# Local attention in a six-stage transformer kernel: another order of producers and consumers, and another use of two PSUM banks

## The chip, the cores and the metric

The kernel runs on one core of one Trainium2 chip. The metric is the device time of one execution in microseconds (us). Before the change the median of 3 runs is 8380.66 us (8370.05 to 8388.55).

## What is computed

Input x is 16 sequences of 512 tokens of 128 numbers, in float32. Six stages follow one another: a mixture of experts, a causal attention, the mixture again, the local stage, a rotary attention, and the local stage again. The change lies in the attention of the local stage. That stage has two layers, and each is (cut from the reference, for one layer):

```
h = shift_token(x)                    # second half of the features one token later
q, k, v = split(h @ wqkv)             # 8 heads of 64
q, k = l2norm(q) * qs, l2norm(k) * ksc
q, k = rotary_xpos(q, k)              # t * cos + rotate_half(t) * sin, scaled by position
o = local_attention(q, k, v)          # windows of 64, each looks at itself and the one before
x = x + o @ wo
x = x + geglu(layernorm(shift_token(x)))
```

The softmax of a query is over the keys of its own window and the one before, at most 64 tokens back and none ahead.

## The kernel before, in words

Each layer of each local stage emits one attention (`LocalAttention.emit`, four times in all) and one feed-forward. An attention runs over 16 sequences. A sequence has 4 blocks of 128 tokens (t = 0..3), and a block has two units of 4 heads (k = 2t and 2t + 1). All five engines walk over the same raster: `LSLOTS` = 16 slots a sequence, 4 a block. A table of offsets says in which slot each step stands, every 4 slots for a step of a block and every 2 for a step of a unit; offsets below 0 belong to the sequence before, those from 16 on to the one after (`due`, `modulo_pipeline`):

```
STATS, APPLY, Y_T = -16, -15, -14
QK, SQUARE, COS, SIN, SQUARES, RN = -12, -12, -10, -9, -8, -7
TURN_Q, TURN_K, NORM, Q_T, K_T = -8, -7, -6, -5, -4
V, MOVE_V = -6, -5
O_T, PROJECT, ADD = 8, 9, 10
SCORE, TOP, EXP, INVERSE, P_T, TIMES_V = -1, 0, 0, 2, 4, 5
```

A slot is no barrier. It only fixes the order of the instructions on each engine; inside a slot the order is that of the code in `body`. Engines meet through semaphores, and every engine takes its instructions strictly in order.

The steps of a block: STATS and APPLY (layer 0 only: layer norm of x, on VectorE, with the power on GpSimd, L123; the result is also stored to Y, L869; layer 1 copies Y to n.out, L874). Y_T transposes the new tokens on TensorE (L1087), and ScalarE copies them to hT, one half shifted. QK makes q and k (L1097), V makes v (L1103). ScalarE squares q and k (L998), VectorE sums the squares (SQUARES, L880) and takes a maximum with 1e-24 (L882); GpSimd raises to -0.5 (RN, L800). VectorE makes the cosine products t1 (L893) and the sine products t2 (L901). GpSimd adds them for q (TURN_Q, L794), VectorE for k (TURN_K, L909), into one tile `qk`; GpSimd normalises both (NORM, L807 and L814). TensorE transposes q (Q_T, L1116) and k (K_T, L1123). ScalarE copies q's transpose; ScalarE and VectorE copy one half each of k's (L915). Then per unit: scores (band matmul L1137 and L1143), row maxima (TOP, L922), exponentials (ScalarE), reciprocal of the sums (INVERSE, L926), division on GpSimd (L820), transposes of P (L1153), copies of them (VectorE L931 for even units, ScalarE for odd), product with v (L1172). O_T copies the result, PROJECT multiplies with wo (L1183), ADD adds it to Y (L938).

PSUM has 8 banks: two for q and k, one for v, two for scores, one for P, one for the product with v, and one, `t_bank`, for four things in turn: the tokens' transposes, q's, k's, and the projection.

Of the kernel before, what the change touches and what calls it, by code (L numbers as in the profile page):

```python
# [668 lines left out]
class LocalAttention:  # L669
# [7 lines left out]
    def __init__(self, ctx, nc):  # L677
# [8 lines left out]
        self.hT_ready = sig("hT_ready", 2)  # L686
# [26 lines left out]
    def emit(self, nc, run, X, Y, W, layer):  # L713
# [5 lines left out]
        with ExitStack() as ctx:  # L719
# [125 lines left out]
            def _(v):  # L845
                if run == 0:
                    for s in (*n.of_vector, self.xs_ready, self.y_made, self.ss_ready, self.terms, self.k_turned,
                              self.kT_ready[1], self.top, self.rsum, self.pT_ready[0], self.moved):
# [28 lines left out]
                def squares(g, t):  # L877
# [26 lines left out]

                def turn_k(g, t):
# [1364 lines left out]
```

## Time and profile before

| what | us |
|---|---|
| median of 3 runs | 8380.66 |
| profiled execution | 8405.85 |
| its span | 8404.1 |
| TensorE busy | 6607.1 (79%) |
| VectorE busy | 5307.2 (63%) |
| ScalarE busy | 3803.0 (45%) |
| GpSimd busy | 3093.0 (37%) |
| mean granted clock of TensorE | 0.897 |

The profile is of one execution; its span lies between the first and the last instruction, and the execution's own time is 1.75 us longer. Busy shares are means over six stages with different limits, so a stage has to be read from its own windows. PE is TensorE, DVE is VectorE, ACT is ScalarE, POOL is GpSimd and SP the queue of transfers. In a timeline a row is one instruction, or several alike in a row (x4); in square brackets stands how long the engine sat idle before it, and what released it. The granted clock is a share of 2.4 GHz; 0.5 is the lower of its two levels, 1.2 GHz.

### The profile page before, as it was taken

The numbers are of one execution on the slowest core, as the hardware profiler recorded it, in microseconds if no ns is written. First come the engines' busy times: TensorE is split into PE (matmuls) and PEld (weight loads), VectorE is DVE, ScalarE is ACT, GpSimd is POOL, SyncE is SP. The second block draws the span as 40 slices with busy tenths as digits, with TensorE's granted clock in tenths as the row PEclk, the third lists the DMA queues.
The fourth block names the chain that finished last, engine by engine and source line by source line (L and its number), as shares of the span: only waits on it lengthen the run. The fifth ranks groups of instructions, "written<-read, shape, count | busy, mean of one in ns | idle before, by whom it ended". The sixth has DMA issues, their size and how long they took to land. (4 is left out here: it accounts for less than half of the span.)

```text
span 8404.1 us, 149648 instructions
## 1 busy us (share of the span) xinstructions
PE 6607.1 (79%) x43200; PEld 3756.6 (45%) x43200; DVE 5307.2 (63%) x11741; ACT 3803.0 (45%) x9576; POOL 3093.0 (37%) x3308
## 2 busy tenths in 40 slices
PE   7896777777688967777788777888886777778887
PEld 4554344444355535554455532222223555445554
DVE  4555777777455567775677665666665777567765
ACT  2222555555322235553455524555554555345552
POOL 0001243434200046662566621111114666347660
PEclk9998777777899989999999986888888999999999
DMA  1000111111000010001000012112211000000001
GB/s 34 1 0 13 48 44 43 43 45 40 14 1 0 1 35 18 17 17 23 17 20 19 19 26 50 41 44 51 50 35 34 18 18 18 22 18 20 20 19 40
DMA packets 166339, 217.88 MB, mean 26 GB/s; under 512 B 82911, under 2 KB 127658, under 8 KB 160554
## 3 DMA queue, kind: packets, MB, share of 16 engines
q1 hardware_dynamic: 163882, 210.16, 10.4%
q8 instruction: 214, 3.51, 0.2%
q14 instruction: 323, 2.65, 0.1%
q10 hardware_dynamic: 1920, 1.57, 0.1%
HBM read 96.86 MB, written 37.75 MB: 16 GB/s over the span
## 5 line engine op out<-in xcount | busy, mean ns | idle before, releaser
L1025 ACT ACTIVATE loc_probs_s<-loc_s,loc_tops 128x128 f32<-128x128 f32 x2048 | 732.2, 364 | 927.5 <-DVE loc_tops L922 617.9
L1579 DVE TENSOR_REDUCE rotary_tops<-rotary_a 128x1 f32<-128x512 f32 x1024 | 656.7, 685 | 398.9 <-PE rotary_a L1867 396.9
L922 DVE TENSOR_REDUCE loc_tops<-loc_s 128x4 f32<-128x512 f32 x512 | 354.1, 692 | 864.8 <-PE loc_s L1143 864.7
L820 POOL TENSOR_TENSOR loc_probs_s<-loc_probs_s,loc_rs 128x512 f32<-128x512 f32 x512 | 536.1, 1047 | 835.0 <-DVE loc_rs L926 835.0
L800 POOL TENSOR_TENSOR loc_rn<-loc_ss,common_minus_half 128x16 f32<-128x16 f32 x256 | 746.4, 2916 | 39.9 <-DVE loc_ss L882 30.5
L1732 ACT ACTIVATE rotary_pT<-rotary_b 128x512 f32<-128x512 f32 x1024 | 548.7, 604 | 354.5 <-PE rotary_b L1897 351.9
L1579 DVE TENSOR_REDUCE causal_tops<-causal_a 128x1 f32<-128x128 f32 (+3 forms) x1024 | 468.3, 486 | 338.5 <-PE causal_a L1870 335.4
L319 ACT ACTIVATE moe_sg<-moe_g 128x512 f32<-128x512 f32 x448 | 265.0, 597 | 782.6 <-PE moe_u L365 782.2
L259 DVE TENSOR_TENSOR moe_h<-moe_sg,moe_u 128x512 f32<-128x512 f32 x448 | 304.7, 686 | 473.2 <-ACT moe_sg L319 446.3
L1867 PE MATMUL rotary_a<-rotary_k_rows,rotary_q_rows 72*128 72x512 bf16 x1024 | 446.9, 438 | 152.8 <-DMA rotary_k_rows<-rotary_k_held 99.7
L363 PE MATMUL moe_g<-moe_hTs,stage_wup 128*128 128x512 f32 (+1 forms) x896 | 494.4, 634 | 78.2 <-DVE moe_h L259 78.2
L1143 PE MATMUL loc_s<-loc_kT,loc_qT 128*64 128x256 f32 x4096 | 554.9, 395 | 0.0
L123 POOL TENSOR_TENSOR moe_norm_rstd<-moe_norm_veps,common_minus_half 128x4 f32<-128x4 f32 x32 | 32.2, 1007 | 1363.6 <-DVE moe_norm_veps L106 1363.6
L1097 PE MATMUL loc_qk<-stage_wqkv,loc_hTs 128*128 128x512 f32 x1024 | 503.3, 615 | 20.0 <-DVE loc_t L901 14.6
L1728 ACT ACTIVATE causal_pT<-causal_pT 128x512 f32<-128x512 f32 (+3 forms) x1024 | 417.1, 461 | 170.0 <-DVE causal_pT L1595 141.9
L1897 PE MATMUL rotary_b<-rotary_q_rows,rotary_k_rows 75*128 75x512 bf16 x1024 | 438.1, 430 | 64.1 <-ACT rotary_pT L1732 53.8
L1595 DVE SCALAR_TENSOR_TENSOR causal_pT<-causal_b,causal_floor 128x512 f32<-128x512 f32 (+3 forms) x1024 | 450.6, 482 | 35.4 <-issue 18.1
L365 PE MATMUL moe_u<-moe_hTs,stage_wup 128*128 128x512 f32 (+1 forms) x896 | 467.6, 604 | 0.0
L1897 PE MATMUL causal_b<-causal_q_rows,causal_k_rows 75*128 75x512 bf16 (+3 forms) x1024 | 365.9, 358 | 124.6 <-DVE causal_pT L1595 124.0
L1183 PE MATMUL loc_t<-stage_wo,loc_oT 128*128 128x128 f32 x2048 | 290.9, 285 | 199.4 <-DVE loc_kT L915 90.7
L1116 PE MATMUL loc_t<-common_ident,loc_qk_turned 128*128 128x128 f32 x1024 | 173.7, 294 | 319.8 <-POOL loc_qk_turned L807 220.1
L1867 PE MATMUL causal_a<-causal_k_rows,causal_q_rows 72*128 72x128 bf16 (+3 forms) x1024 | 356.2, 350 | 84.1 <-DMA causal_k_rows<-causal_k_held 60.6
(262 smaller groups left out, 16219.7 us busy)
## 6 DMA issues: line engine op xcount, KB each, us to landing
loc_v_early<-loc_vs SPq DMA_DIRECT2D x448, 128.0 KB, 2.2
causal_q_rows<-causal_q_held SPq DMA_DIRECT2D x48, 384.0 KB
causal_k_rows<-causal_k_held SPq DMA_DIRECT2D x48, 384.0 KB
rotary_q_rows<-rotary_q_held SPq DMA_DIRECT2D x48, 384.0 KB
rotary_k_rows<-rotary_k_held SPq DMA_DIRECT2D x48, 384.0 KB
causal_k_held<-causal_parts SPq DMA_DIRECT2D x80, 128.0 KB, 3.3
rotary_k_held<-rotary_parts SPq DMA_DIRECT2D x80, 128.0 KB, 5.3
ffn_shifted<-stage_Y SPq DMA_DIRECT2D x64, 128.0 KB
```

Source lines behind the costliest of these rows:

```text
L363: pe.matmul(gate_bank[u % 2][0:m, :], W["wup"][:, col:col + m], hT[:, par, :], start=True, stop=True)
L365: pe.matmul(up_bank[u % 2][0:m, :], W["wup"][:, col + m:col + 2 * m], hT[:, par, :], start=True, stop=True).then_inc(self.up.sem, 1)
L800: pl.tensor_tensor(rn[:, t, :], ss[:, :], W["minus_half"][:, 0:2 * LH], ALU.pow)\
L820: pl.tensor_tensor(p_, p_, rs[:, k, :].unsqueeze(2).broadcast_to([P, UH, BAND]), ALU.mult)\
L1025: act.activation(probs[:, k % 4, j, :], s_bank[k % 2][:, j * BAND:(j + 1) * BAND], ACT.Exp, bias=top[:, k, j:j + 1], accum_out=sums[:, k, ...
L1097: ins = pe.matmul(qk_bank[:, part], hT[:, par, t * P:(t + 1) * P], wqkv[:, part], start=True, stop=True)
L1143: ins = pe.matmul(by_unit_head(bank)[rows[w], 2 * i:2 * i + 2, :], qT[:, t % 2, a, rows[w]], kT[:, a, :, c:c + BAND], start=False, stop=(i ...
L1579: v.tensor_reduce(tops[:, par, b, h:h + 1], a_bank[a % 3][:, 0:keys], AX.X, ALU.max, negate=True).then_inc(self.top.sem, 1)
L1595: v.scalar_tensor_tensor(out=pT[:, c, j, i, q0:SEQ], in0=b_bank[(2 * s + i) % 3][:, q0:SEQ], scalar=0.0, in1=floor[:, j, q0:SEQ], op0=ALU. ...
L1732: act.activation(p_, b_bank[(2 * s + i) % 3][:, :], ACT.Exp).then_inc(self.probs.sem, 1)
L1867: ins = pe.matmul(bank[:, 0:keys], rep["q"][0:PAIR_ROWS, par, h, b * P:(b + 1) * P], rep["k"][0:PAIR_ROWS, par, h, 0:keys], start=True, st ...
L1897: ins = pe.matmul(b_bank[x % 3][:, q0:SEQ], rep["k"][0:ROWS, par, h, kb * P:(kb + 1) * P], rep["q"][0:ROWS, par, h, q0:SEQ], start=True, s ...
```

## The change

Six edits, all in the local attention. (1) The table of offsets: every consumer that stood in its producer's slot now stands one slot or more behind it, copies have offsets of their own (MOVE_Q, MOVE_K, MOVE_P, MOVE_Y), NORM is split in NORM_Q and NORM_K, and a block's last step is in slot 16 instead of 10. (2) In each engine's `body` the order inside a slot is another. (3) `kv_bank` replaces `v_bank`: k's transposes go there in turn with V, so that `t_bank` keeps the tokens, q's transposes and the projection. (4) The shifted half of hT is copied by VectorE instead of ScalarE. (5) Y's copy in layer 0 goes from VectorE to ScalarE (`keep_y`). (6) The maximum with 1e-24 takes a table of constants as its second input.

```
-            STATS, APPLY, Y_T = -16, -15, -14
-            QK, SQUARE, COS, SIN, SQUARES, RN = -12, -12, -10, -9, -8, -7
-            TURN_Q, TURN_K, NORM, Q_T, K_T = -8, -7, -6, -5, -4
-            V, MOVE_V = -6, -5
-            O_T, PROJECT, ADD = 8, 9, 10
-            SCORE, TOP, EXP, INVERSE, P_T, TIMES_V = -1, 0, 0, 2, 4, 5
+            STATS, APPLY, Y_T, MOVE_Y = -16, -15, -14, -13
+            QK, SQUARE, COS, SIN, SQUARES, RN = -10, -9, -9, -8, -8, -7
+            TURN_Q, TURN_K, NORM_Q, NORM_K = -6, -5, -5, -4
+            V, MOVE_V, Q_T, MOVE_Q, K_T, MOVE_K = -4, -3, -3, -2, -2, -1
+            SCORE, TOP, EXP, INVERSE, P_T, MOVE_P, TIMES_V = 1, 2, 2, 4, 6, 7, 9
+            O_T, PROJECT, ADD = 12, 15, 16
...
-                    v.tensor_scalar(ss[:, :], ss[:, :], 1e-24, None, ALU.max).then_inc(self.ss_ready.sem, 1)
+                    v.tensor_tensor(ss[:, :], ss[:, :], W["tiny"], ALU.max).then_inc(self.ss_ready.sem, 1)
...
+                def move_hT(g, par):
+                    v.wait_ge(self.yT_ps.sem, self.yT_ps.at(g, 1))
+                    v.wait_ge(self.v_ps.sem, self.v_ps.at(g, -NB))
+                    v.tensor_copy(hT[H:P, par, 1:SEQ], t_bank[H:P, 0:SEQ - 1]).then_inc(self.hT_ready[1].sem, 1)
...
+                def keep_y(g, par):
+                    act.wait_ge(n.out_ready.sem, n.out_ready.at(g, NB))
+                    copy(slot(Y, g, first), n.out[:, par, :, :]).then_inc(self.y_made.sem, 1)
...
                 def make_v(g, par, t):
-                    pe.wait_ge(self.v_ready.sem, self.v_ready.at(g, t))
+                    for ready in self.kT_ready:
+                        pe.wait_ge(ready.sem, ready.at(g, t))
...
-                def transpose_q(g, t, more):
+                def transpose_q(g, t, next_there):
                     pe.wait_ge(self.q_normed.sem, self.q_normed.at(g, t + 1))
-                    for ready in self.kT_ready:
-                        pe.wait_ge(ready.sem, ready.at(g, t))
...
+                    pe.wait_ge(self.moved.sem, self.moved.at(g, t - NB))
+                    if t == 2 and next_there:
+                        for ready in self.hT_ready:
+                            pe.wait_ge(ready.sem, ready.at(g + 1, 1))
...
                 def transpose_k(g, t):
-                    pe.wait_ge(self.qT_ready.sem, self.qT_ready.at(g, t + 1))
+                    pe.wait_ge(self.v_ready.sem, self.v_ready.at(g, t + 1))
...
-                    for ready in self.kT_ready:
-                        pe.wait_ge(ready.sem, ready.at(g, t + 4 if more else NB))
                     pe.wait_ge(self.moved.sem, self.moved.at(g, t))
+                    if t == 1 and second_there:
+                        for ready in self.hT_ready:
+                            pe.wait_ge(ready.sem, ready.at(g + 2, 1))
+                    elif next_there:
+                        pe.wait_ge(self.qT_ready.sem, self.qT_ready.at(g + 1, t + 1))
```

`move_hT` as shown is VectorE's, `keep_y` ScalarE's; `make_v`, `transpose_q` and `transpose_k` are TensorE's, and the last piece is TensorE's `project`.

How instructions move, at three places. In the rows loc_t is a name of three things: the bank `t_bank` (beside MATMUL and as the input of copies) and the tiles t1 and t2 (outputs of the cosine and sine products). First GpSimd, one block in the steady state, before:

```order
L820 TENSOR_TENSOR loc_probs_s<-loc_probs_s,loc_rs 128x512 [waits loc_rsum]
L807 TENSOR_TENSOR loc_qk_turned<-loc_qk_turned,loc_rn 128x512 [waits loc_q_turned,loc_rn_ready]
L814 TENSOR_TENSOR loc_qk_turned<-loc_qk_turned,loc_rn 128x512 [waits loc_k_turned,loc_rn_ready]
L820 TENSOR_TENSOR loc_probs_s<-loc_probs_s,loc_rs 128x512 [waits loc_rsum]
L794 TENSOR_TENSOR loc_qk_turned<-loc_t 128x512 [waits loc_qT_in_psum,loc_turn_terms]
L800 TENSOR_TENSOR loc_rn<-loc_ss,common_minus_half 128x16 [waits loc_k_normed,loc_ss_ready]
```

and after the change:

```order
L800 TENSOR_TENSOR loc_rn<-loc_ss,common_minus_half 128x16 [waits loc_k_normed,loc_ss_ready]
L820 TENSOR_TENSOR loc_probs_s<-loc_probs_s,loc_rs 128x512 [waits loc_rsum]
L794 TENSOR_TENSOR loc_qk_turned<-loc_t 128x512 [waits loc_qT_in_psum,loc_turn_terms]
L807 TENSOR_TENSOR loc_qk_turned<-loc_qk_turned,loc_rn 128x512 [waits loc_q_turned,loc_rn_ready]
L820 TENSOR_TENSOR loc_probs_s<-loc_probs_s,loc_rs 128x512 [waits loc_rsum]
L814 TENSOR_TENSOR loc_qk_turned<-loc_qk_turned,loc_rn 128x512 [waits loc_k_turned,loc_rn_ready]
```

RN (L800) stood behind TURN_Q (L794) and now stands ahead of it with a division (L820) between; q's and k's normalisations (L807, L814), which were neighbours, have a division between them.

Then VectorE, the same block (L922 and L927 are maxima, L926 and L931 reciprocals), before:

```order
L922 TENSOR_REDUCE loc_tops<-loc_s 128x4 [waits loc_scores]
L926 RECIPROCAL loc_rs<-loc_sums 128x4 [waits loc_probs]
L880 TENSOR_REDUCE loc_ss<-loc_sq 128x16 [waits loc_rn_ready,loc_squares]
L882 TENSOR_SCALAR loc_ss<-loc_ss 128x16 [waits loc_ss_ready]
L915 COPY loc_kT<-loc_t 64x4x128 [waits loc_scores,loc_kT_in_psum]
L931 COPY loc_pT<-loc_p 128x512 [waits loc_pv,loc_pT_in_psum]
L909 TENSOR_TENSOR loc_qk_turned<-loc_t 128x512 [waits loc_kT_in_psum,loc_turn_terms]
L922 TENSOR_REDUCE loc_tops<-loc_s 128x4 [waits loc_scores]
L926 RECIPROCAL loc_rs<-loc_sums 128x4 [waits loc_probs]
L938 TENSOR_TENSOR stage_Y<-loc_t,stage_Y 128x128
L893 TENSOR_TENSOR loc_t<-loc_qk,stage_turn_cos_scaled 128x1024 [waits loc_k_turned,loc_q_turned,loc_squares]
L901 TENSOR_TENSOR loc_t<-loc_qk,stage_turn_sin_scaled 128x512 x2
```

and after:

```order
L900 TENSOR_TENSOR loc_t<-loc_qk,stage_turn_sin_scaled 128x512 x2
L879 TENSOR_REDUCE loc_ss<-loc_sq 128x16 [waits loc_rn_ready,loc_squares]
L881 TENSOR_TENSOR loc_ss<-loc_ss,common_tiny 128x16 [waits loc_ss_ready]
L927 TENSOR_REDUCE loc_tops<-loc_s 128x4 [waits loc_scores]
L931 RECIPROCAL loc_rs<-loc_sums 128x4 [waits loc_probs]
L920 COPY loc_kT<-loc_kv 64x4x128 [waits loc_scores,loc_kT_in_psum]
L936 COPY loc_pT<-loc_p 128x512 [waits loc_pv,loc_pT_in_psum]
L914 TENSOR_TENSOR loc_qk_turned<-loc_t 128x512 [waits loc_kT_in_psum,loc_turn_terms]
L892 TENSOR_TENSOR loc_t<-loc_qk,stage_turn_cos_scaled 128x1024 [waits loc_k_turned,loc_q_turned,loc_squares]
L927 TENSOR_REDUCE loc_tops<-loc_s 128x4 [waits loc_scores]
L931 RECIPROCAL loc_rs<-loc_sums 128x4 [waits loc_probs]
L943 TENSOR_TENSOR stage_Y<-loc_t,stage_Y 128x128
```

The cosine products (L893, now L892) and the sine products (L901, now L900) were neighbours; now the maxima, the reciprocal and the add stand between them. The copy of k's transposes (L915, now L920) stood right behind L882 and now reads `kv_bank`, behind the next maxima.

Last TensorE, first instructions of each step of the same block with their waits, before:

```order
L1103 MATMUL loc_v<-stage_wqkv,loc_hTs 128x512 [waits loc_v_ready]
L1116 MATMUL loc_t<-common_ident,loc_qk_turned 128x128 [waits loc_kT_ready1,loc_result_stored,loc_kT_ready0,loc_q_normed]
L1123 MATMUL loc_t<-common_ident,loc_qk_turned 128x128 [waits loc_qT_ready,loc_k_normed]
L1097 MATMUL loc_qk<-stage_wqkv,loc_hTs 128x512 [waits loc_turn_terms,loc_squares,loc_hT_ready]
L1183 MATMUL loc_t<-stage_wo,loc_oT 128x128 [waits loc_kT_ready1,loc_result_stored,loc_kT_ready0,loc_oT_ready]
```

and after:

```order
L1200 MATMUL loc_t<-stage_wo,loc_oT 128x128 [waits loc_qT_ready,loc_result_stored,loc_oT_ready]
L1117 MATMUL loc_kv<-stage_wqkv,loc_hTs 128x512 [waits loc_kT_ready1,loc_kT_ready0]
L1128 MATMUL loc_t<-common_ident,loc_qk_turned 128x128 [waits loc_result_stored]
L1135 MATMUL loc_kv<-common_ident,loc_qk_turned 128x128 [waits loc_v_ready,loc_k_normed]
L1110 MATMUL loc_qk<-stage_wqkv,loc_hTs 128x512 [waits loc_turn_terms]
```

V (L1103, now L1117) stays ahead of q's transposes (L1116, now L1128) and shares its bank with k's (L1123, now L1135), so it waits for k's copies. Q's transposes no longer wait for k's copies, nor does the projection (L1183, now L1200), which waits for q's copies of the sequence after.

## Rows read from the trace of the kernel before

**Rows 1.** Windows, layers 0 and 1: TensorE, weights, VectorE, ScalarE, GpSimd busy; clock; DMA.
```profile
2985.00:3848.00 863.00, 656.08 (x5312) 427.22 (x5312) 601.54 (x1107) 446.82 (x1441) 542.82 (x400) 0.92 0.07 17
4036.00:4817.00 781.00, 621.77 (x5312) 410.18 (x5312) 547.38 (x900) 446.24 (x1441) 526.14 (x384) 0.98 0.08 19
```

**Rows 2.** Tiles xs (layer 0), n.out (layer 1): ns min/median/max, first and last start.
```profile
L858 DVE TENSOR_SCALAR loc_xs<-X x14: 427/427/428, 3071.0 to 3753.4; 128x512 f32 x14
...
L874 DVE TENSOR_SCALAR loc_norm_out<-stage_Y x56: 220/221/224, 4114.3 to 4729.5; 128x128 f32 x56
```

**Rows 3.** Timeline of TensorE, one block: start, us, instruction, idle before it.
```profile
3092.61 0.41 PE L1137 MATMUL loc_s<-stage_band,ident 128*64 128x512 bf16 x2
...
3096.88 0.66 PE L1116 MATMUL loc_t<-common_ident,loc_qk_turned 128*128 128x128 f32 x4 [1.05 <-POOL loc_qk_turned L807]
...
3102.92 1.13 PE L1183 MATMUL loc_t<-stage_wo,loc_oT 128*128 128x128 f32 x8 [0.97 <-DVE loc_kT L915]
3103.98 0.41 PE L1137 MATMUL loc_s<-stage_band,ident 128*64 128x512 bf16 x2
```

**Rows 4.** Timeline of VectorE, the same block.
```profile
3100.71 1.23 DVE L882 TENSOR_SCALAR loc_ss<-loc_ss 128x16 f32<-128x16 f32 x1
3101.97 0.69 DVE L915 COPY loc_kT<-loc_t 64x512 f32<-64x512 f32 x1
...
3105.30 0.69 DVE L922 TENSOR_REDUCE loc_tops<-loc_s 128x4 f32<-128x512 f32 x1 [1.31 <-PE loc_s L1143]
...
3105.99 0.26 DVE L938 TENSOR_TENSOR stage_Y<-loc_t,stage_Y 128x128 f32 x1
3106.17 1.22 DVE L893 TENSOR_TENSOR loc_t<-loc_qk,stage_turn_cos_scaled 128x1024 f32<-128x1024 f32 x1
```

**Rows 5.** Timeline of VectorE, first block of the run.
```profile
3002.10 1.23 DVE L893 TENSOR_TENSOR loc_t<-loc_qk,stage_turn_cos_scaled 128x1024 f32<-128x1024 f32 x1 [6.29 <-ACT loc_sq L998]
3003.24 1.28 DVE L901 TENSOR_TENSOR loc_t<-loc_qk,stage_turn_sin_scaled 128x512 f32<-128x512 f32 x2
3004.43 1.21 DVE L880 TENSOR_REDUCE loc_ss<-loc_sq 128x16 f32<-128x1024 f32 x1
3005.68 0.22 DVE L882 TENSOR_SCALAR loc_ss<-loc_ss 128x16 f32<-128x16 f32 x1
```

**Rows 6.** Line 882, all runs: ns min/median/max.
```profile
L882 DVE TENSOR_SCALAR loc_ss<-loc_ss x256: 174/1232/1244, 3005.7 to 8168.2; 128x16 f32<-128x16 f32 x128
```

**Rows 7.** Timeline of GpSimd, the same block as rows 3.
```profile
3100.64 1.26 POOL L794 TENSOR_TENSOR loc_qk_turned<-loc_t 128x512 f32<-128x512 f32 x1
```

**Rows 8.** Timeline of VectorE, edge of a sequence, layer 0.
```profile
3070.95 0.43 DVE L858 TENSOR_SCALAR loc_xs<-X 128x512 f32 x1
...
3072.93 0.16 DVE L106 TENSOR_TENSOR loc_norm_veps<-loc_norm_veps,loc_norm_diff 128x4 f32<-128x4 f32 x1
...
3073.74 0.68 DVE L909 TENSOR_TENSOR loc_qk_turned<-loc_t 128x512 f32<-128x512 f32 x1
```

**Rows 9.** Timeline of TensorE, the same edge.
```profile
3078.68 1.11 PE L1087 MATMUL loc_t<-common_ident,loc_norm_out 128*128 128x128 f32 x4 [4.03 <-DVE stage_Y L938]
```

**Rows 10.** Window after such an edge; columns as in rows 1.
```profile
6463.00:6467.00 4.00, 3.53 (x10) 2.12 (x10) 2.57 (x5) 0.87 (x5) 4.00 (x4) 0.57 0.00 0
```

**Rows 11.** Timeline of GpSimd, the edge of rows 8.
```profile
3073.18 1.01 POOL L123 TENSOR_TENSOR loc_norm_rstd<-loc_norm_veps,common_minus_half 128x4 f32<-128x4 f32 x1 [6.03 <-DVE loc_norm_veps L106]
3074.15 1.17 POOL L820 TENSOR_TENSOR loc_probs_s<-loc_probs_s,loc_rs 128x512 f32<-128x512 f32 x1
...
3076.51 2.90 POOL L800 TENSOR_TENSOR loc_rn<-loc_ss,common_minus_half 128x16 f32<-128x16 f32 x1
3079.38 1.03 POOL L820 TENSOR_TENSOR loc_probs_s<-loc_probs_s,loc_rs 128x512 f32<-128x512 f32 x1
```

**Rows 12.** Timeline of VectorE, end of the run.
```profile
3811.23 1.22 DVE L893 TENSOR_TENSOR loc_t<-loc_qk,stage_turn_cos_scaled 128x1024 f32<-128x1024 f32 x1
...
3847.36 0.29 DVE L938 TENSOR_TENSOR stage_Y<-loc_t,stage_Y 128x128 f32<-128x128 f32 x1 [4.14 <-PE loc_t L1183]
```

More of the change, by code:

```diff
@@ L685, in __init__ @@
         self.yT_ps = sig("yT_in_psum", 1)
[L686 removed]
+        self.hT_ready = [sig(f"hT_ready{j}", 1) for j in range(2)]
         self.qkv = sig("qkv_ready", NB)
@@ L840, in body @@
                                 norms(g + d, t)
+                        for d, _ in in_slot(s, STATS):
+                            if d in there and layer == 0:
+                                n.pool(pl, g + d, W["minus_half"])
                 modulo_pipeline(pl, first, body)
@@ L947, in body @@
                                 inverse(g + d, k)
+                        for d, t in in_slot(s, MOVE_K, NB):
+                            if d in there:
+                                take_kT(g + d, t)
+                        for d, k in in_slot(s, MOVE_P, UNITS, 2):
+                            if d in there and k % 2 == 0:
+                                move_pT(g + d, k)
                         for d, t in in_slot(s, ADD, NB):
@@ L950, in body @@
                                 add(g + d, t)
-                        for d, t in in_slot(s, SQUARES, NB):
+                        for d, _ in in_slot(s, MOVE_Y):
                             if d in there:
-                                squares(g + d, t)
+                                move_hT(g + d, par if d == 0 else 1 - par)
+                        for d, t in in_slot(s, TURN_K, NB):
+                            if d in there:
+                                turn_k(g + d, t)
                         for d, t in in_slot(s, COS, NB):
@@ L1059, in body @@
                                 square_qk(g + d, t)
-                        for d, k in in_slot(s, P_T, UNITS, 2):
-                            if d in there and k % 2 == 1:
-                                move_pT(g + d, k)
-                        for d, _ in in_slot(s, Y_T):
-                            if d in there:
-                                move_hT(g + d, par if d == 0 else 1 - par)
+                        for d, _ in in_slot(s, MOVE_Y):
+                            if d in there and layer == 0:
+                                keep_y(g + d, par if d == 0 else 1 - par)
                 modulo_pipeline(act, first, body)
@@ L1215, in body @@
                                 times_v(g + d, par if d == 0 else 1 - par, k)
+                        for d, _ in in_slot(s, Y_T):
+                            if d in there:
+                                transpose_y(g + d, par if d == 0 else 1 - par)
                 modulo_pipeline(pe, first, body)
```

103 lines of the change are left out of this document (47 added, 56 removed).

## The prediction

> **What bounds the kernel now.** I first read the windows of the four runs of the local attention (the second pair is like the first). Layer 0 takes 863 us a run and layer 1 takes 781, together 3288 us of the span, and no engine is busy through them: TensorE has 656 of 863 us, VectorE 602 [rows 1]. So something is waited for in turn. The sequence starts give the repeat: the 13 steps of layer 0 take (3753.4 - 3071.0)/13 = 52.5 us each, and those of layer 1, from the first to the last group of four copies, about 47.3 us [rows 2].
>
> Then I read one block of 128 tokens (a quarter of a sequence) on each engine. On TensorE it lasts from one band matmul at 3092.61 to the next of its kind at 3103.98, 11.37 us. In it are two idle pieces: 1.05 us before the transposes of q, released by GpSimd's normalisation, and 0.97 us before the projection, released by VectorE's copy of k [rows 3]. The reader should see that TensorE is occupied for only 11.37 - 2.02 = 9.35 us. The reason for the second piece stands on VectorE: the small maximum L882 (16 elements a partition) takes 1.23 us where it once took 0.22, and the copy of k stands behind it [rows 4, 5]. Its median over 256 cases is 1232 ns, its least 174 [rows 6]; it ends at 3101.94, just behind GpSimd's TURN_Q, which ends at 3101.90 [rows 4, 7]. The projection writes the same bank as the transposes and waits for that copy; the next scores stand behind the projection, the maxima wait for the scores, the division and q's normalisation for the maxima, and q's transposes for the normalisation. It is one ring through four engines, once a block.
>
> At the edge of a sequence of layer 0 VectorE does statistics and normalisation between two maxima [rows 8]; TensorE sits idle 4.03 us before the transposes of the new tokens [rows 9], and after such a piece a stretch of 4 us has a mean granted clock of 0.57, mostly the 1.2 GHz level [rows 10]. That is why layer 0 is over 5 us a sequence longer.
>
> **The change, part by part.** *The old ring is cut.* K's transposes and V share one bank now; q's transposes, the projection and the new tokens the other. The projection no longer waits for k's copies, so that part of VectorE's queue leaves TensorE's path. Each of the two idle pieces goes unless something else comes late.
>
> *What is late next.* I followed the waits of the new order once around a block with durations of rows. Most consumers have over 1 us to spare. One ring does not: the cosine products overwrite t1, so they wait for GpSimd's TURN_Q of the block before; TURN_Q now stands behind the power RN and a division; RN waits for the sum of squares, which stands on VectorE behind the sine products, and these behind the maxima and the cosine products. Before, TURN_Q stood ahead of RN. The ring, once a block: RN 2.87 (start to start of the next), division 1.03 [rows 11]; TURN_Q 1.26 [rows 7]; handoff 0.1 (L106 ends at 3073.09, GpSimd starts at 3073.18) [rows 8, 11]; cosine 1.14, sine 1.19, squares 1.25, each start to start [rows 5]; maxima and reciprocal 0.69, the add 0.18 [rows 4]; the maximum as a tensor_tensor, by L106, the nearest in size, 0.16 [rows 8]; handoff 0.1. Sum 9.97, about 10.0 us. TensorE's 9.35 fits inside, with some 0.6 us idle.
>
> *TURN_K beside GpSimd.* L909 reads two SBUF tiles and in the new order falls at the end of RN and the start of the division. In one row it ran from 3073.74 to 3074.42 [rows 8] while a division started at 3074.15 and took 1.17 instead of 1.03 [rows 11]. I add that 0.13: 10.1 us a block, 40.4 a sequence. The bounds are 0 and the whole 0.68 of L909.
>
> *The maximum.* 1.23 becomes 0.16 (bounds 0.16 and 1.23): GpSimd's instruction before it, NORM_K, ends some 0.9 us earlier in the ring, so nothing should hold it. That gain is inside the 10.0.
>
> *The edge of layer 1.* The copies to n.out fall where VectorE is free. The transposes of the new tokens cost TensorE 0.6 (by those of q, 0.66 [rows 3]); then the projection waits for the copies of both halves, now one on ScalarE and one on VectorE side by side: 0.69 by k's copy, and 0.26 from that copy's end at 3102.66 to TensorE [rows 3, 4], about 1.0. Four blocks hold 4 x (10.1 - 9.35) = 3 us of slack on TensorE, which covers the 1.6; I price it at 0.
>
> *The edge of layer 0.* RN now stands behind the statistics and, on GpSimd, behind rstd: 3070.95 to 3073.09 is 2.14, handoff 0.09, 0.97 to the next instruction, less the usual handoff: 3.1 us straight into the ring [rows 8, 11]. TensorE will be idle in two pieces: I estimate 1.5 us before the tokens' transposes, while VectorE normalises, and 2.5 before the projection, which waits behind maxima, reciprocal and three copies on VectorE (0.69 each by rows 4) less what runs beside them. Their sum is near the 4.03 after which the clock was low, so I take one fall. It costs 4 x (1 - 0.57) = 1.7 us of full-speed work [rows 10]. Sequence: 40.4 + 3.1 + 1.7 = 45.2. Bounds: no fall, or the longer one of rival 4.
>
> *The deeper order.* After the last cosine products 25 slots remain where there were 20. The old 20 took 3847.65 - 3811.23 = 36.4 us, 1.8 each [rows 12]; five more in each of four runs are 36 us. The fill has as many blocks as before.
>
> *At nothing.* Y's copy goes to ScalarE behind its squaring. ScalarE has 447 of 863 us of work [rows 1]; without that room it would cost up to 0.68 a sequence, by L909 of the same size [rows 8]. SP issues the same copies of v, two slots later, past nothing, and they are read 12 slots after V is copied. The table of constants is 8 KB beside x's 4 MB.
>
> **Sum.** Layer 0: 52.5 - 45.2 = 7.3; layer 1: 47.3 - 40.4 = 6.9. Fifteen steps in each of two runs: 30 x 14.2 = 426, less 36: 390 us. The profiled execution took 8405.9 us and would take about 8016. The median of the runs is 8380.7, 0.3% lower, and gives 8380.7 - 390, so **7990 us**.
>
> **Rivals.** 1. *TensorE is the bound.* If the waits overlap better than my ring, a sequence is 4 x 9.35 + 0.6 + 1.0 = 39.0 in layer 1 and 38.0 + 3.1 = 41.1 in layer 0. 30 x (8.3 + 11.4) - 36 = 555 saved: 7826. For it: every engine has room. Against: t1 has one buffer, so the ring is real.
>
> 2. *VectorE and GpSimd exclude each other more.* If each TURN_K holds the division for its whole 0.68, a block is 10.65: layer 1 42.6, layer 0 47.4, saved 30 x (4.7 + 5.1) - 36 = 258: 8123. For it: the row of 1.17. Against: L909 overlapped GpSimd there by 0.27 and cost 0.13. The Trainium skill, "SBUF — State Buffer", section "Who interferes with whom", says that a VectorE instruction with two SBUF inputs and a GpSimd instruction that reads SBUF exclude one another, so that the new form of the maximum, too, is held wherever it meets GpSimd at work. By that rule this rival is likelier than rival 1; the trace agrees in the 1.17, though with half of the overlap.
>
> 3. *The change only moves the ring.* Q and k still pass through one tile qk and one GpSimd queue, so k's transposes may wait for NORM_K where the projection waited for k's copy, and the block stays at 11.35. Then layer 1 is 45.4 and layer 0 50.2: 30 x (1.9 + 2.3) - 36 = 90: 8291. Against: that ring (k's transposes, QK, P's transposes, projection, scores, maxima, division, NORM_K) sums to some 8 us on my walk around the block.
>
> 4. *Slower: the clock stays low after the edge of layer 0*, where the projection now waits behind Y's transposes and VectorE's queue. A block of TensorE at the lower level is at most 2 x 9.35 = 18.7, so 8.6 more than 10.1. The point where it decides: (390/30 + 1.7)/8.6 = 1.7 such blocks per edge. Two blocks give 30 x (17.2 - 1.7) = 465 more: 8455. Against: the old edge idles longer, and layer 0's mean clock of 0.92 puts (1 - 0.92)/0.5 of 863 us, 138 us, at the low level, 8.6 us a sequence; layer 1's is 0.98 [rows 1].
>
> **Chances.** Forecast 0.55, rival 1 0.14, rival 2 0.15, rivals 3 and 4 0.08 each. A measurement of this kernel tells about 0.2%, 17 us, from no change. Rival 3 with more lost at the edges, and rival 4 at its break-even, end inside that: same 0.04, taken half from each; slower 0.08, the rest of rival 4 and a slow tail of rival 3; faster 0.88. The range takes in rivals 1 and 2: 7820 to 8150; outside lie rivals 3 and 4 and a tail.
>
> **What would show it.** Sequence steps of some 40 us in layer 1 and 45 in layer 0. The cosine products released by GpSimd's TURN_Q, k's transposes by NORM_K, and L882's successor under 0.25 us. The projection no longer released by VectorE's copy of k, only once a sequence by hT. TensorE idle 0.5 to 0.8 us a block. I am wrong if blocks are 9.4 us with TensorE never idle (rival 1), if TURN_K or a division is lengthened (rival 2), if blocks stay above 11 (rival 3), or if layer 0's mean clock falls below 0.92 (rival 4).

## The result, and the profile after

The changed kernel takes 8068.88 us (median of 4 runs, 8048.32 to 8082.41), beside it the kernel before 8382.26 (4 runs). The ratio is 0.962, 95% interval 0.9599 to 0.9642: 313 us less, inside the range and 79 us above the forecast of 7990. In the profiled executions the span goes from 8404.1 to 8056.0; the four runs of the attention, each from VectorE's first instruction to the last ADD, take 2950.8 us where they took 3287.0, and the other 12 us lie in stages that the change doesn't touch.

The windows of the four runs of the changed kernel (layers 0, 1, 0, 1; columns as in [rows 1]):

```profile
2998.50:3783.10 784.60, 643.87 (x5312) 429.87 (x5312) 574.66 (x1107) 431.92 (x1441) 566.21 (x400) 0.92 0.09 19
3972.10:4669.60 697.50, 598.83 (x5312) 404.07 (x5312) 528.45 (x915) 424.23 (x1425) 554.88 (x384) 0.99 0.10 21
6196.20:6966.30 770.10, 637.97 (x5312) 425.82 (x5312) 580.84 (x1107) 429.85 (x1440) 565.12 (x400) 0.93 0.09 20
7152.50:7851.10 698.60, 601.04 (x5312) 404.47 (x5312) 528.52 (x915) 424.34 (x1425) 555.07 (x384) 0.98 0.10 21
```

Layer 1 went from 781 to 697.5, layer 0 from 863 to 784.6 in the first run and 770.1 in the third; the clocks of the layers stayed [rows 1]. The sequence starts, which answer to [rows 2], of the first run, the third, and layer 1:

```profile
L860 DVE TENSOR_SCALAR loc_xs<-X x14: 426/427/429, 3078.5 to 3698.8; 128x512 f32 x14
...
L860 DVE TENSOR_SCALAR loc_xs<-X x14: 426/427/429, 6275.8 to 6882.5; 128x512 f32 x14
...
L873 DVE TENSOR_SCALAR loc_norm_out<-stage_Y x56: 211/227/238, 4044.9 to 4590.5; 128x128 f32 x56
```

A sequence of layer 0 takes 620.3/13 = 47.7 us in the first run and 606.7/13 = 46.7 in the third, one of layer 1 41.9 (from first copies to first copies 4044.85 to 4590.06, 13 steps). The forecast was 45.2 and 40.4.

One block of layer 1 on VectorE, then on GpSimd, then on TensorE (its edge included):

```profile
4372.54 0.69 DVE L936 COPY loc_pT<-loc_p 128x512 f32<-128x512 f32 x1 [1.21 <-PE loc_p L1165]
4373.15 1.39 DVE L914 TENSOR_TENSOR loc_qk_turned<-loc_t 128x512 f32<-128x512 f32 x1
4375.76 1.22 DVE L892 TENSOR_TENSOR loc_t<-loc_qk,stage_turn_cos_scaled 128x1024 f32<-128x1024 f32 x1 [1.22 <-POOL loc_qk_turned L794]
...
4380.20 0.17 DVE L881 TENSOR_TENSOR loc_ss<-loc_ss,common_tiny 128x16 f32<-128x16 f32 x1
```
```profile
4372.95 1.04 POOL L820 TENSOR_TENSOR loc_probs_s<-loc_probs_s,loc_rs 128x512 f32<-128x512 f32 x1
4373.95 1.72 POOL L794 TENSOR_TENSOR loc_qk_turned<-loc_t 128x512 f32<-128x512 f32 x1
...
4380.53 2.98 POOL L800 TENSOR_TENSOR loc_rn<-loc_ss,common_minus_half 128x16 f32<-128x16 f32 x1 [0.74 <-DVE loc_ss L881]
```
```profile
4377.90 0.66 PE L1128 MATMUL loc_t<-common_ident,loc_qk_turned 128*128 128x128 f32 x4 [1.34 <-DVE stage_Y L943]
...
4380.15 0.66 PE L1135 MATMUL loc_kv<-common_ident,loc_qk_turned 128*128 128x128 f32 x4
...
4384.65 1.13 PE L1200 MATMUL loc_t<-stage_wo,loc_oT 128*128 128x128 f32 x8 [1.25 <-DVE loc_hTs L908]
```

The ring is there: the cosine products (L892) wait for TURN_Q (L794), RN (L800) for the maximum (L881). But two members are longer than in [rows 7, 8]: TURN_K (L914) 1.39 us instead of 0.68, TURN_Q 1.72 instead of 1.26. TURN_K starts 0.2 us into the division, and TURN_Q, started at 4373.95, ends 1.13 us after TURN_K. On TensorE k's transposes (L1135) wait for nothing; the idle piece, 1.34 us, is ahead of q's, and what releases it is the ADD (L943), which frees their bank and stands on VectorE behind the cosine products. The projection (L1200) waits only once a sequence.

The cosine products at an edge of layer 0, third run:

```profile
6364.29 1.22 DVE L892 TENSOR_TENSOR loc_t<-loc_qk,stage_turn_cos_scaled 128x1024 f32<-128x1024 f32 x1 [1.22 <-POOL loc_qk_turned L794]
6378.01 1.23 DVE L892 TENSOR_TENSOR loc_t<-loc_qk,stage_turn_cos_scaled 128x1024 f32<-128x1024 f32 x1
6390.22 1.23 DVE L892 TENSOR_TENSOR loc_t<-loc_qk,stage_turn_cos_scaled 128x1024 f32<-128x1024 f32 x1
6400.67 1.22 DVE L892 TENSOR_TENSOR loc_t<-loc_qk,stage_turn_cos_scaled 128x1024 f32<-128x1024 f32 x1 [1.22 <-POOL loc_qk_turned L794]
6411.13 1.23 DVE L892 TENSOR_TENSOR loc_t<-loc_qk,stage_turn_cos_scaled 128x1024 f32<-128x1024 f32 x1 [1.22 <-POOL loc_qk_turned L794]
```

Steps of 13.72, 12.21, 10.45 and 10.46: a plain block is 10.46, and the edge adds 3.26 and 1.75. TensorE at that edge, and the maxima on VectorE behind it:

```profile
6376.45 2.05 PE L1200 MATMUL loc_t<-stage_wo,loc_oT 128*128 128x128 f32 x8 [2.62 <-DVE loc_hTs L908]
...
6378.85 1.92 PE L1155 MATMUL loc_s<-loc_kT,loc_qT 128*64 128x256 f32 x8
```
```profile
6380.82 0.69 DVE L927 TENSOR_REDUCE loc_tops<-loc_s 128x4 f32<-128x512 f32 x1 [1.59 <-PE loc_s L1155]
```

Behind the idle piece, from the start of the projection to that of the product with v, TensorE takes 4.11 us (6376.45 to 6380.56); the same steps one block later take 2.09 (6387.58 to 6389.67). The granted clock is 0.62 in the 4 us from 6378 on and 1.00 in the next 4. The maxima wait 1.59 us for the slow scores (L1155), and that delay is most of the 1.75.

### The profile page after: what moved, and what is told of

Its sections match the earlier page's. It is cut to its first block and busy times, and to the rows that moved or that the text cites. A ratio compares the mean times of both kernels' runs of the same rounds, so it can differ in the third digit from the quotient of the medians.

```text
span 8056.0 us, 149661 instructions
## 1 busy us (share of the span) xinstructions
PE 6500.5 (81%) x43200; PEld 3734.4 (46%) x43200; DVE 5219.2 (65%) x11773; ACT 3725.4 (46%) x9544; POOL 3198.3 (40%) x3308
## 5 line engine op out<-in xcount | busy, mean ns | idle before, releaser
L800 POOL TENSOR_TENSOR loc_rn<-loc_ss,common_minus_half 128x16 f32<-128x16 f32 x256 | 748.4, 2923 | 253.2 <-DVE loc_ss L881 253.2
L820 POOL TENSOR_TENSOR loc_probs_s<-loc_probs_s,loc_rs 128x512 f32<-128x512 f32 x512 | 533.1, 1041 | 318.5 <-DVE loc_rs L931 318.5
L1155 PE MATMUL loc_s<-loc_kT,loc_qT 128*64 128x256 f32 x4096 | 551.6, 393 | 0.0
L892 DVE TENSOR_TENSOR loc_t<-loc_qk,stage_turn_cos_scaled 128x1024 f32<-128x1024 f32 x256 | 313.5, 1225 | 273.2 <-POOL loc_qk_turned L794 243.2
L1036 ACT ACTIVATION_READ_ACCUMULATOR loc_probs_s<-loc_s,loc_tops 128x1 f32 x2048 | 422.9, 207 | 0.0
L927 DVE TENSOR_REDUCE loc_tops<-loc_s 128x4 f32<-128x512 f32 x512 | 350.3, 684 | 87.9 <-PE loc_s L1155 76.2
```

The lines of the kernel that those rows point to most:

```text
L800: pl.tensor_tensor(rn[:, t, :], ss[:, :], W["minus_half"][:, 0:2 * LH], ALU.pow)\
L820: pl.tensor_tensor(p_, p_, rs[:, k, :].unsqueeze(2).broadcast_to([P, UH, BAND]), ALU.mult)\
L1036: act.activation(probs[:, k % 4, j, :], s_bank[k % 2][:, j * BAND:(j + 1) * BAND], ACT.Exp, bias=top[:, k, j:j + 1], accum_out=sums[:, k, ...
L1155: ins = pe.matmul(by_unit_head(bank)[rows[w], 2 * i:2 * i + 2, :], qT[:, t % 2, a, rows[w]], kT[:, a, :, c:c + BAND], start=False, stop=(i ...
```

## The experiments

Ratios are to the kernel before, timed on the same chip. Beside the first four experiments it took 8380.27 us, beside the next four 8386.59, beside the last three 8357.94; across these groups ratios are to be compared, not times. Each step of a block is the difference between the starts of two cosine products, as above. The edits are shown shortened.

**TURN_K listed ahead of the copy of P on VectorE.**

```diff
+ for d, t in in_slot(s, TURN_K, NB): turn_k(g + d, t)
  for d, k in in_slot(s, MOVE_P, UNITS, 2): move_pT(g + d, k)
  ...
- for d, t in in_slot(s, TURN_K, NB): turn_k(g + d, t)
```

> The changed kernel with TURN_K listed ahead of the copy of P in VectorE's slot, instead of behind it. Theory A (the ring through t1 has 0.46 us a block more than its parts, because TURN_K starts inside the division, is held to its end and then holds TURN_Q, which takes 1.72 instead of 1.26): TURN_K falls in VectorE's idle time beside RN, takes 0.68 again, TURN_Q takes 1.26, a block goes from 10.46 to about 10.0 us, and 256 blocks give about 115 us: 7955 us (7930 to 7990). Theory B (TURN_K is held by whatever runs on GpSimd, RN too): TURN_K stays at 1.3 us or more, the copy of P and the maxima behind it come later, 8070 to 8200 us. Theory C (TensorE's queue sets 10.46, the ring only follows): blocks stay at 10.46 with TURN_K short, 8070 us.

Measured: 8013.0 us, ratio 0.956 (0.9525 to 0.9595). Lines 914 and 794 over all runs, then a block on VectorE and on GpSimd:

```profile
L914 DVE TENSOR_TENSOR loc_qk_turned<-loc_t x256: 684/693/694, 3017.5 to 7781.3; 128x512 f32<-128x512 f32 x128
...
L794 POOL TENSOR_TENSOR loc_qk_turned<-loc_t x256: 1257/1268/1592, 3021.0 to 7783.8; 128x512 f32<-128x512 f32 x128
```
```profile
4374.43 1.23 DVE L892 TENSOR_TENSOR loc_t<-loc_qk,stage_turn_cos_scaled 128x1024 f32<-128x1024 f32 x1 [1.23 <-POOL loc_qk_turned L794]
...
4380.49 0.69 DVE L914 TENSOR_TENSOR loc_qk_turned<-loc_t 128x512 f32<-128x512 f32 x1
...
4384.45 1.22 DVE L892 TENSOR_TENSOR loc_t<-loc_qk,stage_turn_cos_scaled 128x1024 f32<-128x1024 f32 x1 [2.08 <-POOL loc_qk_turned L794]
```
```profile
4379.21 2.91 POOL L800 TENSOR_TENSOR loc_rn<-loc_ss,common_minus_half 128x16 f32<-128x16 f32 x1 [0.75 <-DVE loc_ss L881]
...
4383.09 1.27 POOL L794 TENSOR_TENSOR loc_qk_turned<-loc_t 128x512 f32<-128x512 f32 x1
```

Theory A for the block: 10.02 us, the 9.97 of the ring's sum; in it TURN_K takes 0.69 wholly beside RN. Layer 1 gains 26.3 us a run (671.2). Layer 0 gains only 5 and 9, because its edge grows from about 5.0 to about 6.0 us; why it grows no run shows. So the time falls by 56 us, half of what was expected, and lies above A's 7930 to 7990. B and C fall.

**Two buffers of t1 and t2**, indexed by t % 2; the cosine products wait for the turns of one block earlier.

```diff
-v.wait_ge(self.q_turned.sem, self.q_turned.at(g, t))
-v.wait_ge(self.k_turned.sem, self.k_turned.at(g, t))
+v.wait_ge(self.q_turned.sem, self.q_turned.at(g, t - 1))
+v.wait_ge(self.k_turned.sem, self.k_turned.at(g, t - 1))
```

> The changed kernel with two buffers of t1 and t2, so that the cosine products wait for the TURN_Q and TURN_K of one block earlier. Theory A (the wait of the cosine products for TURN_Q is what sets the block): the ring is cut, TensorE with 9.35 us of work a block is next, a block takes 9.4 to 9.6, 256 blocks give 220 to 270 us less some 50 us at the edges that the slack covered: 7830 to 7900 us. Theory C (another ring of nearly the same length stands behind it, through the ADD that q's transposes wait for, or through RN, division and NORM_Q on GpSimd): blocks of 10.2 to 10.5, 8000 to 8070 us.

Measured: 7854.93, ratio 0.9372 (0.9347 to 0.9397). One block of layer 1:

```profile
4362.71 1.21 DVE L892 TENSOR_TENSOR loc_t<-loc_qk,stage_turn_cos_scaled 128x1024 f32<-128x1024 f32 x1
...
4371.85 1.21 DVE L892 TENSOR_TENSOR loc_t<-loc_qk,stage_turn_cos_scaled 128x1024 f32<-128x1024 f32 x1
```

Theory A: the cosine products no longer wait for TURN_Q, the block falls to 9.15 us and layer 1 to 640.4 a run. That is less than the 9.4 to 9.6 forecast from TensorE's 9.35 us, so the 9.35 is no floor. The edges of layer 1 now cost 1.4 to 2.6 us, which the slack had covered.

**RN one slot later, behind TURN_Q.**

```diff
-QK, SQUARE, COS, SIN, SQUARES, RN = -10, -9, -9, -8, -8, -7
+QK, SQUARE, COS, SIN, SQUARES, RN = -10, -9, -9, -8, -8, -6
```

> The changed kernel with RN one slot later, behind TURN_Q on GpSimd as it stood before the change. Theory A (RN ahead of TURN_Q puts 2.87 us of RN, and the sum of squares ahead of it, into the ring of t1): the cosine products no longer wait for RN, and a block takes 9.4 to 9.9 us, 7830 to 7950 us. Theory D (GpSimd's later NORM_Q then makes q's transposes late, and the ring goes through RN, NORM_Q, q's transposes, scores, maxima and division instead): blocks of 10.5 or more, 8070 us or slower.

Measured: 7858.9, ratio 0.9375 (0.9355 to 0.9395). Two blocks of layer 1:

```profile
4343.51 1.23 DVE L892 TENSOR_TENSOR loc_t<-loc_qk,stage_turn_cos_scaled 128x1024 f32<-128x1024 f32 x1
...
4352.56 1.23 DVE L892 TENSOR_TENSOR loc_t<-loc_qk,stage_turn_cos_scaled 128x1024 f32<-128x1024 f32 x1
...
4361.80 1.23 DVE L892 TENSOR_TENSOR loc_t<-loc_qk,stage_turn_cos_scaled 128x1024 f32<-128x1024 f32 x1
```

Blocks take 9.05 to 9.24 us, less than A's 9.4 to 9.9. Theory A. One number in the table of offsets was worth as much as the second buffers: the change itself had put RN into the ring.

**The old form of the maximum in the new order.**

```diff
-v.tensor_tensor(ss[:, :], ss[:, :], W["tiny"], ALU.max)
+v.tensor_scalar(ss[:, :], ss[:, :], 1e-24, None, ALU.max)
```

> The changed kernel with the maximum of the sum of squares as a tensor_scalar with 1e-24 again, all else as in the changed kernel. Theory A (in the new order GpSimd is idle when the maximum runs, so its form doesn't matter): the line takes 0.17 to 0.25 us and the time is the changed kernel's, 8050 to 8085 us. Theory E (the form is what made the gain; the old form is held on GpSimd to 1.2 us again, and RN waits for it): a block is 1.0 us longer, 8300 to 8330 us.

Measured: 8065.14, ratio 0.9627 (0.9608 to 0.9647), and the line takes 0.174 to 0.177 us in all 256 cases. Theory A.

**The new form of the maximum alone, in the kernel before** (the last edit, the other way round).

> The kernel before with one part of the change alone: the maximum of the sum of squares as a tensor_tensor with a tile of constants. In the kernel before, the line takes 1.23 us, ending with GpSimd's TURN_Q. Theory A (the old form alone is held by GpSimd's instruction, the new one isn't): the line takes 0.17 us, the copy of k and the projection come up to 1.0 us earlier in each block, 8140 to 8250 us. Theory B (an instruction with two SBUF inputs is held in the same way, as TURN_K is by the division in the changed kernel): the line stays at about 1.2 us, 8370 to 8395 us.

Measured: 8390.28, ratio 1.0004 (0.9985 to 1.0022). Theory B; one block on VectorE and on GpSimd:

```profile
3119.00 1.24 DVE L882 TENSOR_TENSOR loc_ss<-loc_ss,common_tiny 128x16 f32<-128x16 f32 x1
```
```profile
3118.93 1.27 POOL L794 TENSOR_TENSOR loc_qk_turned<-loc_t 128x512 f32<-128x512 f32 x1
```

It starts just behind TURN_Q and ends with it, as in [rows 4, 7]. So both forms take 1.24 us beside TURN_Q, and both 0.17 where GpSimd is idle: this part of the change is worth nothing, and what shortened the line is where it now stands beside GpSimd.

**The split of the banks alone, in the kernel before**: k's transposes move to v's bank, with the waits that belong to it.

```diff
-v_bank = pb("v")
+kv_bank = pb("kv")
...
-for ready in self.kT_ready: pe.wait_ge(ready.sem, ready.at(g, t + 4 if more else NB))   # project
+pe.wait_ge(self.qT_ready.sem, self.qT_ready.at(g, t + 4 if more else NB))
```

> The kernel before with another part of the change alone: k's transposes and V share one PSUM bank, q's transposes, the projection and the new tokens the other; order and maximum as before. Theory A (the shared bank closes the old ring; without it the projection waits for nothing): a block goes from 11.36 to 9.5 to 10.4 us, 8130 to 8250 us. Theory B (the old order closes another ring of nearly the same length, since scores still stand one slot behind k's copies, which stand behind the held maximum): blocks above 11 us, 8310 to 8390 us.

Measured: 8209.77, ratio 0.9791 (0.975 to 0.9831). A block of layer 1, with the maximum and the projection behind it:

```profile
4365.57 1.22 DVE L893 TENSOR_TENSOR loc_t<-loc_qk,stage_turn_cos_scaled 128x1024 f32<-128x1024 f32 x1
...
4375.84 1.21 DVE L893 TENSOR_TENSOR loc_t<-loc_qk,stage_turn_cos_scaled 128x1024 f32<-128x1024 f32 x1
...
4381.78 1.24 DVE L882 TENSOR_SCALAR loc_ss<-loc_ss 128x16 f32<-128x16 f32 x1
```
```profile
4382.86 1.06 PE L1180 MATMUL loc_t<-stage_wo,loc_oT 128*128 128x128 f32 x8
```

Blocks take 10.16 and 10.27 us with the maximum still at 1.24, and TensorE is no longer idle before the projection (L1180, without a bracket). Theory A: the shared bank closed the old ring, and without it a block is even shorter than the changed kernel's 10.46. This alone is worth 177 us, more than half of the change's 313. What the rest of the change adds lies at the edges and in the drain (what is left of a run behind its last cosine products): a sequence of layer 1 takes 43.0 to 44.6 us here (10.54 + 12.06 or 13.66 + 10.16 + 10.26), and 41.9 in the changed kernel. The order with the old banks was not tried.

**The projection behind the scores and P x V in TensorE's slot.**

```diff
-project(g + d, t, d + 1 in there, d + 2 in there)    # first in the slot
...
+project(g + d, t, d + 1 in there, d + 2 in there)    # behind times_v, ahead of transpose_y
```

> The changed kernel with the projection listed last but one in TensorE's slot, behind the scores and P x V instead of ahead of them. In a block the ring through t1 sets the time, so blocks stay at 10.46 and layer 1 at 697 us a run. At the edge of layer 0 the projection waits 2.62 us for the copy of the new tokens, with TensorE idle and then at half clock. Theory A (of the edge of about 5.0 to 8.7 us, 3.1 is the ring's and the rest is this idle piece with the clock that falls after it): scores and P x V fill the idle piece, the clock stays up, an edge costs 3.1 to 4.0, 30 edges give 30 to 100 us: 7970 to 8040 us. Theory B (the whole edge is VectorE's and GpSimd's ring, TensorE's idle time costs nothing): no change, 8055 to 8085 us.

Measured: 8040.35, ratio 0.9586 (0.9547 to 0.9626). TensorE at an edge of layer 0 and the window behind it, first of the changed kernel, then of this one:

```profile
3320.21 1.10 PE L1099 MATMUL loc_t<-common_ident,loc_norm_out 128*128 128x128 f32 x4 [1.20 <-DVE loc_norm_out L114]
3323.93 2.05 PE L1200 MATMUL loc_t<-stage_wo,loc_oT 128*128 128x128 f32 x8 [2.62 <-DVE loc_hTs L908]
...
3324.00:3328.00 4.00, 4.00 (x18) 2.84 (x20) 2.57 (x2) 1.59 (x4) 2.10 (x2) 0.50 0.00 0
```
```profile
3319.22 1.09 PE L1099 MATMUL loc_t<-common_ident,loc_norm_out 128*128 128x128 f32 x4 [1.20 <-DVE loc_norm_out L114]
...
3322.93 1.13 PE L1200 MATMUL loc_t<-stage_wo,loc_oT 128*128 128x128 f32 x8 [0.95 <-DVE loc_hTs L908]
...
3323.00:3327.00 4.00, 2.68 (x17) 1.95 (x18) 3.87 (x6) 2.73 (x9) 2.64 (x3) 1.00 0.00 0
```

In the changed kernel TensorE idles 1.20 and 2.62 us, and the next 4 us are granted 0.50, the lower level; here the scores lie between, the piece is 0.95 and the clock stays up. In the third run the steps at an edge become 13.7 and 10.37: the 1.75 is gone and the 3.26 stays. Layer 0 falls to 769.6 and 748.1 us, 15 and 22 less. Layer 1 stays at 697.4: there the ring on the other engines ends last. The time is 28 us less, at A's lower end, and its interval overlaps the changed kernel's (0.9599 to 0.9642), so it is the traces that decide for A. The edit takes away the idle piece and the low clock together and doesn't part the two.

**These edits together** (second buffers, TURN_K early, projection late).

> The changed kernel with two buffers of t1 and t2, TURN_K ahead of the copy of P, and the projection behind the scores and P x V. Theory A (TensorE's own work, about 8.8 us a block without idle pieces, is the next bound, and the idle piece at the edges is filled): blocks of 8.8 to 9.1 us, edges of 1 to 4 us, 7650 to 7780 us. Theory B (GpSimd's queue, with 8.3 us of work a block and one more power in layer 0, or VectorE's with the statistics, takes over at the edges): blocks of 9.1, edges of layer 0 of 5 us or more, 7800 to 7850 us.

Measured: 7708.38, ratio 0.9195 (0.9154 to 0.9237). Blocks of 8.5 to 8.9 us; layers 1 and 0:

```profile
3865.00:4483.30 618.30, 591.07 (x5312) 400.94 (x5312) 502.64 (x915) 422.80 (x1425) 526.75 (x384) 0.98 0.11 24
6019.00:6695.30 676.30, 604.17 (x5312) 402.88 (x5312) 541.95 (x1107) 428.41 (x1440) 547.34 (x400) 0.98 0.10 23
```

Theory A: in layer 1 TensorE is busy for 591 of 618 us, so little is left for another bound; no run tested it. In layer 0 the first step at an edge is still 13.7 us and more.

**Y's copy back on VectorE in layer 0.**

```diff
+v.tensor_scalar(slot(Y, g, first), n.out[:, par, :, :], 1.0, None, ALU.mult)    # behind vector_apply
-keep_y(g + d, par if d == 0 else 1 - par)    # ScalarE
```

> The changed kernel with one part undone: in layer 0 the new tokens' copy into Y stands on VectorE again, behind the four normalisations, instead of on ScalarE. The prediction priced this part at nothing. Theory A (at the edge VectorE has 2.87 us of RN beside it, and the ring waits on GpSimd): the copy's 0.43 to 0.69 us lies beside RN, no change, 8050 to 8090 us. Theory B (the projection waits at the edge for the copy of the new tokens on VectorE, which stands behind this copy, and TensorE's clock falls): an edge costs 0.7 to 1.5 us more, 8090 to 8115 us.

Measured: 8085.99, ratio 0.967 (0.9638 to 0.9701). The time lies in A's range, but the kernel before was faster on this chip, and the ratio is 0.005 above the changed kernel's 0.962, some 40 us; the two intervals just touch. The projection at an edge of layer 0:

```profile
3326.68 2.04 PE L1200 MATMUL loc_t<-stage_wo,loc_oT 128*128 128x128 f32 x8 [3.17 <-DVE loc_hTs L911]
```

It waits 3.17 us where it waited 2.62. Layer 0 takes 796.0 and 791.8 us, 11 and 22 more than in the changed kernel, layer 1 the same: 33/30 = 1.1 us an edge, as B has it. But not all of that is the copy's. VectorE pauses here at six edges of the third run, where the changed kernel has no pause (see the last section). At edges without a pause the two steps are mostly 13.86 and 12.58 in the first run, where they were 13.69 and 12.21: 0.5 us. So B has the mechanism and the copy costs some 0.5 us an edge more on VectorE than on ScalarE; that it is free on ScalarE no run shows.

**Two more edits on top of the three**: in layer 0 the copies of the new tokens' transposes first in their slot, and then also the statistics ahead of the sine products.

```diff
+for d, _ in in_slot(s, MOVE_Y): move_hT(...)    # ahead of MOVE_K, layer 0, VectorE and ScalarE
...
+for d, _ in in_slot(s, STATS): stats(g + d)    # ahead of SIN
```

> The three edits of e8_all_three, and in layer 0 the copies of the new tokens' transposes stand first in their slot on VectorE and ScalarE, ahead of the copies of k and of P. In e8_all_three the projection still waits 1.68 us for VectorE's copy at such an edge, 23.5 us a run. Theory A (that wait is in TensorE's path): 1.4 us less at 30 edges, 7650 to 7680 us. Theory B (k's and P's copies, 0.7 to 1.4 us later, delay the scores or P x V by as much): 7695 to 7730 us.

> As e10_four, and the statistics of layer 0 stand ahead of the sine products on VectorE instead of behind the sums of squares, so that GpSimd's rstd runs beside sine and squares and the normalisation doesn't wait for it. In e8_all_three TensorE waits 45.8 us a run for the normalised tokens of layer 0. Theory A: that wait falls by 1.0 to 2.0 us an edge, 30 to 60 us less than e10_four. Theory B (the next q, k product waits for the sine products, which are 2.14 us later): TensorE's wait only moves there, the same as e10_four within 20 us.

Measured: 7686.14, ratio 0.9189 (0.9157 to 0.9221), and 7680.42, ratio 0.9177 (0.9139 to 0.9216). The first time lies between its theories; the ratio is the three edits' 0.9195 within the intervals, and layer 0 takes 684.1 and 677.0 where it took 684.0 and 676.3: theory B. The second is 6 us below the first, as B has it; its layer 0 takes 672.4 and 665.7, 0.8 us an edge less, between the theories. The intervals don't separate it from the three edits. All three versions beat both kernels by over 4%.

## Why the prediction was right, and where not

*The new ring* was right in its members and in its sum: 9.97 worked out, 10.01 to 10.02 measured once TURN_K was out of the way (4384.45 - 4374.43). That RN ahead of TURN_Q and the single t1 close it, two separate cuts showed (9.15 and 9.05 to 9.24).

*TURN_K beside GpSimd* is the step that failed, by its size: 0.13 us, measured 10.46 - 10.01 = 0.45. The row it rested on [rows 8, 11] had TURN_K ahead of the division. In the new order the division is ahead; TURN_K is held to its end and then holds TURN_Q, which is in the ring: 1.72 - 1.26 = 0.46. Rival 2 had the mechanism, with the wrong one held. The block of 10.46 instead of 10.1 makes 4 x 0.36 = 1.4 of the 1.5 us by which a sequence is longer than forecast, some 23 us a run. The Trainium skill, "SBUF — State Buffer", section "Who interferes with whom", which rival 2 cites, also says that the order of issue decides who blocks whom. For the division, TURN_K and TURN_Q the trace agrees in who waits, though each is 0.13 us short of a full wait: 0.84 left of the division and 0.68 make 1.52 (1.39 measured), 0.59 left of TURN_K and 1.26 make 1.85 (1.72). For RN it doesn't: it reads SBUF too, and TURN_K took 0.69 us wholly beside its 2.91.

*The edges* were right: layer 1 costs 41.9 - 4 x 10.46 = 0.1 (forecast 0), layer 0 in the third run 46.7 - 41.8 = 4.9 (forecast 3.1 + 1.7). The late projection took the second piece away and left 3.26, the ring's. The rows of the edge speak for the low clock as most of the second piece, as forecast: 4.11 us for 2.09 us of work. No run parts it from the idle piece. In the first run the edge is 1.0 us longer, by pauses of VectorE which the prediction did not have (last section).

*The deeper drain* was wrong in sign. I took 1.8 us a slot from [rows 12] and added 9 us a run. The last cosine products and the last ADD of the first run:

```profile
3751.29 1.22 DVE L892 TENSOR_TENSOR loc_t<-loc_qk,stage_turn_cos_scaled 128x1024 f32<-128x1024 f32 x1 [1.22 <-POOL loc_qk_turned L794]
...
3782.81 0.29 DVE L943 TENSOR_TENSOR stage_Y<-loc_t,stage_Y 128x128 f32<-128x128 f32 x1 [2.18 <-PE loc_t L1200]
```

That is 31.8 us for 25 slots, 1.3 each, where 20 took 36.4 in the first run and 37.8 to 38.4 in the other three. With the split alone 20 slots still take 34.7 us, so most of the gain comes with the rest of the change and not with the old ring's end; which part brings it no run shows. In the first run the drain is 13.6 us better than forecast.

*The maximum*: its time came out as predicted (0.175). My reading of the kernel before, that its length was the reason of the idle piece ahead of the projection, stays untested: no run shortened it in the old order. The split shows only that the wait through the shared bank was needed for the piece, since without that wait the piece is gone with the maximum still at 1.24. *K's transposes* do not wait for NORM_K; TensorE's idle piece is ahead of q's, 1.34 us where 0.5 to 0.8 was forecast, and comes from the ADD, still through the same ring. *TensorE's 9.35 us* a block was read as work that nothing can shorten, and rival 1 was priced by it; blocks of 9.15, 9.05 and 8.5 us show that it held more than the work. *Y's copy* at nothing: no run contradicts it on ScalarE; on VectorE it would have cost some 0.5 us an edge.

Together: 390 forecast, less 2 x 23 (blocks of layer 1), less 2 x 23 (blocks of layer 0), less 15 (longer edges of the first run), plus 59 (the drain of all four runs: 36 charged, 23 gained) gives 342; the attention runs show 336. From there to 313: 12 us more are saved in other stages, and 35 go because the profiled execution of the kernel before lay 24 us above its median and that of the changed kernel 11 below. That the forecast missed by no more than 79 us is in part luck: 107 us of misses on one side met 59 on the other.

## What to carry to other kernels

When a reorder cuts one ring, walk the next one through every queue and single buffer, and ask of each step that was moved ahead whether something in the ring now stands behind it: one offset (RN) was worth 2.5%. Where VectorE and GpSimd instructions with SBUF inputs sit side by side, price both orders of start, and move the one that has slack into a gap. Work that is ready, put ahead of a waiting instruction in TensorE's queue, shortens the idle piece and can keep the clock up; here that took 1.75 us off an edge.

## What the runs showed of the hardware that was not expected

A VectorE instruction of 16 elements a partition takes 1.24 us beside a GpSimd addition and 0.17 without, with one tile input or two. GpSimd's power of the same 16 elements takes 2.9 us and doesn't lengthen VectorE's addition beside it (0.69 us, in the run with TURN_K early).

In the changed kernel's first run of layer 0, and in none of its other runs, VectorE pauses at every second sequence before two instructions, and the trace shows nothing that it waits for:

```profile
3170.50 0.69 DVE L927 TENSOR_REDUCE loc_tops<-loc_s 128x4 f32<-128x512 f32 x1 [1.80 <-issue]
...
3172.86 0.29 DVE L943 TENSOR_TENSOR stage_Y<-loc_t,stage_Y 128x128 f32 x1 [1.58 <-issue]
```

Six times each, 11.1 and 10.3 us in all. It makes the first step of every second edge 17.3 to 17.7 us instead of 13.7; the step behind is then 10.4 instead of 12.2, so that 2.0 us are left. The kernel before has no such pause. With the second buffers, with the three edits, and with Y's copy on VectorE, the third run pauses too, six times before the maxima.

The profile names one thing that happens just then, a queue that carries instructions. In the 8 us from 3168 on it shows

```profile
q14 instruction: 3, 0.02, 1.1%
```

Three packets fall beside this pause and beside each of the other five, and two in the 86 to 88 us from one pause to the next; in the kernel before there are none between 3200 and 3600. But the changed kernel's third run moves as many, 10 or 11 in 200 us, and doesn't pause. So the loading of instructions is a lead and not a shown cause.
